# Where an attention loop takes its semaphores down, and which maxima it computes first

### What does this kernel compute?

```
xn = layernorm(x)                                   # x: 4 x 1024 x 128
q, k, v = heads(xn @ w_qkv.T)                       # 16 heads of 8 columns
attn = q @ k.T * 8**-0.5
attn += take(q @ rpe_k_table, clip(j - i, -31, 31) + 31)
attn += take(k @ rpe_q_table, clip(j - i, -31, 31) + 31)   # by rows of k
attn = softmax(attn)
out = attn @ v + segment_sum(attn by distance) @ rpe_v_table
x + out @ w_proj.T + b_proj + routed_ffn(xn)        # 64 experts, 6 per token
```

### What was edited?

Three things change together.

- The 19 instructions at the end of a pass go. A new `take` hangs the decrement on the third matmul of a chosen unit (`ins.then_inc(sem, -count)`); only those of `s1_read` and `s2_read` stay instructions of their own, in slots 11 and 14 of the odd head. Most waits that stood together ahead of an instruction are spread: some go behind the first matmul of a unit (`behind_first`, `behind_second`), that of the windows goes behind the scores (`quarter`). In slot 4 the product for the distances moves behind the second unit.
- In slot 1 the maxima come first: TensorE transposes `top` ahead of the first unit, and VectorE runs the maxima chain ahead of that unit's reduction.
- SyncE issues rows 0 and 2 of the maxima; the middle row is issued by ScalarE in slot 4, behind the copy `dq_e`.

```diff
@@ -507,7 +508,7 @@
                 if on(0):
 
                     sp.wait_ge(mparts_ready, h + 1)
-                    for n in range(3):
+                    for n in (0, 2):
                         sp.dma_start(Q2[ROW_M + n:ROW_M + n + 1, h % PAIR, :].rearrange("p (c j) -> p c j", j=TILE),
                                      mparts[:, n, :]).then_inc(mrow_in, 16)
...
-                wait(pe, sem_, value - per * gone[0])
-
+            seen, taken = Counter(), Counter()
+
+            def own(sem_, value):
+
+                if value > taken[sem_.name]:
+                    pe.wait_ge(sem_, value - taken[sem_.name])
+                    seen[sem_.name] = max(seen[sem_.name], value)
+
+            def take(ins, sem_, count):
+
+                if seen[sem_.name] - taken[sem_.name] >= count:
+                    ins.then_inc(sem_, -count)
+                    taken[sem_.name] += count
...
-                return bias(bank, half, J, r) or ins
-
-            def first_unit(h, u):
+                            issued.append(ins)
+                            if len(issued) == 1:
+                                behind_first()
+                if quarter is not None:
+                    quarter()
+                ins = bias(bank, half, J, r) or ins
+                ins.then_inc(ready, 1)
+                return issued[2]
...
+            def first_unit(h, u, behind_first):
+
+                def quarter():
+                    own(wt_in[u // 4], WINDOWS * (h + 1))
 
                 if u == 0:
-                    own(rows1_in, ROWS_IN * (h + 1), ROWS_IN)
-                if u % 4 == 0:
-                    own(wt_in[u // 4], WINDOWS * (h + 1), WINDOWS)
-                own(s1_read, SLOTS * h + u - 1, SLOTS)
-                scores(u % 2, u % 2, u // 2, h % PAIR, Q1, K1).then_inc(s1_ready, 1)
-
-            def second_unit(h, u):
+                    own(rows1_in, ROWS_IN * (h + 1))
+                own(s1_read, SLOTS * h + u - 1)
+                return scores(u % 2, u % 2, u // 2, h % PAIR, Q1, K1, s1_ready, behind_first,
+                              quarter if u in FIRST else None)
+
+            def second_unit(h, u, behind_first):
 
                 if u == 0:
-                    own(rows2_in, ROWS_IN * (h + 1), ROWS_IN)
-                    own(mrow_in, 48 * (h + 1), 48)
-                own(s2_read, SLOTS * h + u - 1, SLOTS)
-                scores(2 + u % 2, u % 2, u // 2, h % PAIR, Q2, K2).then_inc(s2_ready, 1)
+                    own(mrow_in, 48 * (h + 1))
+                own(s2_read, SLOTS * h + u - 1)
+                return scores(2 + u % 2, u % 2, u // 2, h % PAIR, Q2, K2, s2_ready, behind_first)
 
...
-                    if on(1):
-                        first_unit(h + 1, s)
                     if s == 1 and on(0):
 
-                        own(top_ready, h + 1, 1)
+                        own(top_ready, h + 1)
...
                         pe.transpose(PS[0:TILE, 6, 0:P], top[:, :], ident[:, :]).then_inc(top_psum, 1)
+
+                    def behind_first():
+
+                        if s == 4 and on(4):
+                            own(qd_in, TABLES * ((h + 4) // 2) + (TABLES if h % 2 else 32))
+                        if s == 6 and on(0):
+                            own(rows2_in, ROWS_IN * (h + 1))
+                        if s == 7 and on(3):
+                            own(ka_in, TABLES * ((h + 3) // 2) + (32 if h % 2 else TABLES))
+                        if s == 8 and on(0):
+                            own(v_ready, h + 1)
+                        if s == 12 and on(-1):
+                            own(toe_in, 16 * sum(fresh(k) for k in range(h)))
+                        if s == 13 and looped:
+                            pe.wait_ge(win_in[0], heads_done)
+
+                    def behind_second():
+
+                        if s == 4 and looped:
+                            pe.wait_ge(key_read, key_turn)
+                        if s == 7 and looped:
+                            pe.wait_ge(dq_copied, dq_turn)
+                        if s == 8 and on(0):
+                            own(o_copied, h - 1)
+                        if s == 13 and looped:
+                            pe.wait_ge(win_in[1], heads_done)
+
+                    if on(1):
+                        ins = first_unit(h + 1, s, behind_first)
+                        if s == 0:
+                            take(ins, wt_in[2], WINDOWS)
+                        if s == 1:
+                            take(ins, v_ready, 1)
...
+                    ins = None
+                    if s >= LAG and on(0):
+                        ins = second_unit(h, s - LAG, behind_second)
+                    elif s < LAG and on(-1):
+                        ins = second_unit(h - 1, s + SLOTS - LAG, behind_second)
+                    else:
+                        behind_second()
+                    if ins is not None:
+                        if s == 9:
+                            take(ins, wt_in[0], WINDOWS)
...
+                        if s == 15:
+                            take(ins, on_ready, 1)
                     if s == 4 and on(4):
 
-                        own(qd_in, TABLES * ((h + 4) // 2) + (TABLES if h % 2 else 32), TABLES // 2)
                         top_free(h + 1)
-                        if looped:
-                            pe.wait_ge(key_read, key_turn)
...
                         for a in range(2):
                             ins = mm(MISC[:, 512 * a:512 * a + 512], tabq[:, :], Qd[:, 512 * a:512 * a + 512])
                         ins.then_inc(dq_psum, 1)
-                    if s >= LAG and on(0):
-                        second_unit(h, s - LAG)
-                    if s < LAG and on(-1):
-                        second_unit(h - 1, s + SLOTS - LAG)
...
                     if s == 7 and on(3):
 
-                        if looped:
-                        own(dq_in, 16 * (h + 4), 16)
-                        own(ka_in, TABLES * ((h + 3) // 2) + (32 if h % 2 else TABLES), TABLES // 2)
+                        own(dq_in, 16 * (h + 4))
...
-                        if looped:
-                            for part in range(2):
-                                pe.wait_ge(win_in[part], heads_done)
-                        else:
-                        own(toe_in, 16 * sum(fresh(k) for k in range(h)), 8)
                         near()
...
+                    if s == 11 and looped and h % 2:
+                        pe.sem_inc(s1_read, -2 * SLOTS)
+                        taken[s1_read.name] += 2 * SLOTS
+                    if s == 14 and looped and h % 2:
+                        pe.sem_inc(s2_read, -2 * SLOTS)
+                        taken[s2_read.name] += 2 * SLOTS
...
                 with nc.Fori(0, n, engines=[pe.engine], hint_back_edge=True, head_slot={pe.engine: 0}):
                     iteration(h, True)
                     iteration(h + 1, True)
-                    pe.sem_inc(s1_read, -2 * SLOTS)
-                    pe.sem_inc(s2_read, -2 * SLOTS)
-                    pe.sem_inc(rows1_in, -2 * ROWS_IN)
-                    pe.sem_inc(rows2_in, -2 * ROWS_IN)
-                    for q in range(CHUNKS):
...
-                    pe.sem_inc(qd_in, -TABLES)
-                    pe.sem_inc(ka_in, -TABLES)
-                gone[0] += 2 * n
...
+                    if s == 4 and on(0):
+                        act.wait_ge(mparts_ready, h + 1)
+                        act.dma_start(Q2[ROW_M + 1:ROW_M + 2, c % PAIR, :].rearrange("p (c j) -> p c j", j=TILE),
+                                      mparts[:, 1, :]).then_inc(mrow_in, 16)
...
@@ -1525,12 +1605,6 @@
                         dve.drain()
                         wait(dve, top_psum, h)
                         dve.tensor_reduce(top[:, :], tops[:, h % 2, :, :].rearrange("p j c -> p c j"), AX.X, ALU.max).then_inc(top_ready, 1)
-                    if on(1):
-
-                        dve.wait_ge(s1_ready, SLOTS * (h + 1) + s + 1)
-                        dve.tensor_reduce(tops[:, (h + 1) % 2, s // 2, 16 * (s % 2):16 * (s % 2) + 16],
-                                          PS[:, s % 2, :].rearrange("p (c i) -> p c i", i=TILE), AX.X, ALU.max,
-                                          apply_transpose=True).then_inc(s1_read, 1)
                     if s == 1 and on(0):
...
                         dve.tensor_copy(mparts[:, 2, :], mx[:, 2, :]).then_inc(mparts_ready, 1)
+                    if on(1):
+
+                        dve.wait_ge(s1_ready, SLOTS * (h + 1) + s + 1)
+                        dve.tensor_reduce(tops[:, (h + 1) % 2, s // 2, 16 * (s % 2):16 * (s % 2) + 16],
+                                          PS[:, s % 2, :].rearrange("p (c i) -> p c i", i=TILE), AX.X, ALU.max,
+                                          apply_transpose=True).then_inc(s1_read, 1)
```

More of the change, by code:

```diff
@@ L20 @@
+from collections import Counter
 from contextlib import ExitStack
@@ L800, in lists_by_slot, with spans @@
                 ins.then_inc(lists_psum, 1)
```

(53 more changed lines are left out.)

57 lines of the change are left out of this document (35 added, 22 removed).

### What did one profiled run look like?

The page is one execution under the profiler, slowest core; times in us unless marked ns, Lnnn a source line. Parts: engine busy times, 40 slices in busy tenths (PEclk is TensorE's granted clock), DMA queues, the critical chain, the costliest instruction groups (busy, mean ns, idle before and its releaser), DMA issues.

```text
span 1844.8 us, 68738 instructions
## 1 busy us (share of the span) xinstructions
PE 1544.4 (84%) x29626; PEld 1013.3 (55%) x29626; DVE 1148.5 (62%) x2468; ACT 799.9 (43%) x1408; POOL 542.0 (29%) x555
## 2 busy tenths in 40 slices
PE   3385598898999998888989988988898898898887
PEld 2142355555665555555657655555555565565665
DVE  7274567766676666776744655656656566565662
ACT  2133145544454444444531444445544444454444
POOL 3153122222221122221333332333333333332332
PEclk9787569877787778887985777679979688787889
DMA  3764656755555555555664665556656556565552
GB/s 80 148 165 137 193 161 182 211 159 161 159 163 151 146 153 145 154 167 158 181 174 122 184 168 164 138 150 189 177 146 181 142 153 167 167 167 163 153 136 65
DMA packets 264394, 289.58 MB, mean 157 GB/s; under 512 B 45289, under 2 KB 195938, under 8 KB 264272
## 3 DMA queue, kind: packets, MB, share of 16 engines
q1 hardware_dynamic: 150400, 230.92, 42.7%
q10 hardware_dynamic: 102400, 50.35, 11.3%
q0 software_dynamic: 11472, 6.83, 2.7%
HBM read 173.84 MB, written 116.43 MB: 157 GB/s over the span
## 4 chain that ended last, share of the span: by engine, by line
PE 62%; DVE 16%; issue 7%; DMA 6%; SPq 5%; DVEq 2%; ACT 1%; POOL 0%; ACTq 0%; POOLq 0%
PE PS L726 54%; DVE tops L1531 8%; PE PS L1003 5%; DMA Q<-mparts 4%; DVE dq_s L1572 2%; SPq L431 1%; SPq L511 1%; DVEq L1543 1%; SPq L398 1%; PE PS L988 1%; DVE top L1527 1%; DVEq L1525 1%; SPq L443 1%; DVE KT L1463 1%; ACT PT L1201 0%
## 5 line engine op out<-in xcount | busy, mean ns | idle before, releaser
L1531 DVE TRANSPOSE_TENSOR_REDUCE tops<-PS 128x16 f32<-128x512 f32 x1024 | 702.4, 703 | 452.8 <-PE PS L726 438.2
L726 PE MATMUL PS<-Q,K 65*32 65x512 bf16 (+29 forms) x11904 | 769.1, 371 | 186.7 <-issue 81.5
L1201 ACT ACTIVATE PT<-PS 128x512 f32<-128x512 f32 x1024 | 595.7, 598 | 621.2 <-PE PS L726 617.6
L726 PEld LDWEIGHTS PS<-Q,K 65*32 65x32 bf16 (+1 forms) x11904 | 341.3, 110 | 435.2 <-issue 293.4
L667 POOL COPY WP<-PT 128x768 f32<-128x768 f32 x128 | 105.5, 824 | 982.4 <-PE PS L726 968.0
L726 PE MATMUL PS<-PT,Vst 128*9 128x256 f32 (+7 forms) x7552 | 385.2, 327 | 0.5 <-ACT PT L1201 0.5
L726 PE MATMUL PS<-WT,eye 96*32 96x96 bf16 (+2 forms) x4352 | 305.1, 226 | 0.0
L726 PEld LDWEIGHTS PS<-PT,Vst 128*9 128x9 f32 x7552 | 195.2, 102 | 79.7 <-issue 25.3
L726 PEld LDWEIGHTS PS<-WT,eye 96*32 96x32 bf16 x4352 | 197.1, 111 | 34.7 <-issue 7.9
L686 POOL TENSOR_TENSOR ajp<-dq_s,ajp 128x508 bf16<-128x508 f32 x128 | 149.1, 1165 | 10.5
L1003 PE MATMUL PS<-ident,dq_s 127*128 127x127 f32 x512 | 116.7, 371 | 12.7 <-DMA dq_s<-dq_d 10.0
(11 more groups left out here) (205 smaller groups left out, 1042.1 us busy)
## 6 DMA issues: line engine op xcount, KB each, us to landing
aj_d<-ajp SPq DMA_DIRECT2D x256, 192.0 KB
WT<-aj_d ACTq DMA_DIRECT2D x256, 192.0 KB, 3.1
dq_d<-dq_e SPq DMA_DIRECT2D x64, 512.0 KB, 4.6
dq_s<-dq_d SPq DMA_DIRECT2D x64, 512.0 KB
TOE<-toe_d SPq DMA_DIRECT2D x33, 768.0 KB, 6.9
Q<-q_img SPq DMA_DIRECT2D x128, 120.0 KB, 2.7
K<-k_img SPq DMA_DIRECT2D x128, 120.0 KB, 3.4
q_img<-PT SPq DMA_DIRECT2D x48, 128.0 KB, 2.4
```

What stands on the lines that cost most here:

```text
L726: return pe.matmul(o, l, r, start=start, stop=stop, skip_group_check=True)
L1201: act.activation(PT[:, TILE + N * J + 512 * half:TILE + N * J + 512 * half + 512], PS[:, 2 + u % 2, :], ACT.Exp).then_inc(s2_read, 1)
L1531: dve.tensor_reduce(tops[:, (h + 1) % 2, s // 2, 16 * (s % 2):16 * (s % 2) + 16], PS[:, s % 2, :].rearrange("p (c i) -> p c i", i=TILE), A ...
```

### How long did it take before?

| | |
|---|---|
| time, median of 3 runs | 1852.1 us (1845.82 to 1872.19) |
| profiled execution, own time | 1846.57 us |
| its span, first to last instruction | 1844.8 us |
| mean granted TensorE clock | 0.789 of full speed |
| TensorE matmul busy | 1544.4 us (84%) |
| VectorE busy | 1148.5 us (62%) |
| ScalarE busy | 799.9 us (43%) |

### What happened to the run time?

Run time went down by 5.5%.

The changed kernel takes **1742.9 us** (median of 10 runs, 1726.6 to 1773.7) where the kernel before took 1849.0 on the same chip: a ratio of **0.945** (95% interval 0.939 to 0.951). Times are medians of all runs; the ratios with an interval are taken over those within 1.5% of the kernel's fastest. The direction was forecast. The time lies in the range for 8 in 10 (1565 to 1820), but outside the forecast's own range (1600 to 1720): the gain is 106 us where 205 were forecast. The profiled execution took 1754.3 us, about 0.7% above the median.

The account below looks back on a forecast made before the run. TensorE was taken as the bound, held up by pauses at ends of passes and the clock falling behind them. 1846.6 - 237 (loops, head 26) + 32 (costs per head) = 1641.6, with factor 1.003 1647 us; 8-in-10 range 1565 to 1820.

Parts of the forecast that it names:

- The pauses go: Ends of passes: without the take-downs TensorE no longer stops 2.48 us at each of 27 ends, 67 us.
- The pass of the first loop, 39.0 us: First loop: a pass at full clock, 41.5 us, less its pause of 2.5; gain 124 us over 12 passes.
- The middle row, +0.4 us in every head: Second scores: ScalarE's row leaves when the copy starts, so unit 0 waits about 0.5 us; cost 0.4 us a head.
- Head 26, 10 us: Head behind the first loop's last end: 27.8 us at 0.57 against 18.3 at full clock, a gain of 10 us.
- take-downs on matmuls: TensorE: 31 decrements per pass carried by matmuls cost 0; upper bound 126 us.
- spread waits: TensorE: wait instructions moved apart gain 0 to 1.65 us a head, taken as 0.3.
- maxima first: VectorE and TensorE: unit 3 waits for its bank, unit 4 comes later; cost 0.4 us a head.
- No row wait is left: Odd heads, second loop: the row wait falls under 1.5 us, 75 us less, 1572 us; chance 0.12.
- The late middle row: Second scores: a 1.8 us stall in every head brings the clock down, 187 us back, 1834 us; chance 0.17.
- The clock falls anyhow: TensorE: pauses only coincide with the falls, so only their length is gained, 1817 us; chance 0.08.
- Slower: Second scores: the row behind slow windows stalls unit 0 by 4 us, 290 us back, 1937 us; chance 0.08.
- It does not do what it says: TensorE: a take-down on a matmul holds the sequencer like an instruction, about 1930 us; chance 0.03.

Follow-up runs that it names:

- e8: e6 with 18 counts of an unread semaphore put at each end of a pass, a pause of 2.33 us; 1772.4 us.
- e11: e6 with 10 semaphore instructions instead of 18 at each end of a pass, pauses of 1.1 us; 1609.9 us.
- e6: Take-downs on matmuls as in the change, maxima last on VectorE, all three rows on SyncE, table behind the rows; 1578.3 us.
- e1: The change's take-downs alone: VectorE's order and the middle row's place undone; 1684.8 us, ratio to before 0.914.
- e2: The whole change, but SyncE issues all three rows, the middle one included; 1692.8 us, ratio to before 0.918.
- e7: The kernel before, whole, with the table moved behind its three rows; 1798.1 us.
- e5: The whole change with all three rows on SyncE and the table behind them; 1601.4 us.
- e12: The whole change with ScalarE's middle row in slot 2 and the table behind SyncE's two rows; 1599.1 us, ratio to before 0.858.
- e10: e6 with the distance product ahead of the second unit in slot 4, as before the change; 1571.7 us, ratio to before 0.856.
- e4: The whole change, but VectorE reduces the first unit ahead of the maxima chain again; 1813.7 us, ratio to before 0.986.
- e9: The whole change, but ScalarE issues the middle row in slot 2 instead of 4, table still ahead of the rows; 1710.1 us, ratio to before 0.924.
- e3: The whole change with the table moved behind SyncE's rows 0 and 2; 1790.4 us, ratio to before 0.971.

### Why was the prediction right in direction and too high in gain?

**Right, with its size.** The pauses go, with their 2.48 us, and no idle time is left at the ends. That the clock falls because of them, and that this costs about three times their length, is what e8 and e11 show. The two take-downs left as instructions are hidden. Unit 3 waits for VectorE, 0.70 us, where unit 4 did. ScalarE's row leaves as the copy starts, 0.01 us behind it. Even heads wait 0.45 us (loop 1) and 0.73 us (loop 2) ahead of unit 0 where 0.5 was said, and take 19.1 us in loop 2 where 18.3 + 0.5 = 18.8 follows from its terms.

**Wrong: 113 us of the forecast** (1641.6 us for the profiled execution; it took 1754.3). That the time still lies in the range for 8 in 10 is partly luck: the range reached that far for a late row in even heads and for a clock that falls anyhow, and the time was lost in odd heads. Three terms of the sum make up the difference.

*The pass of the first loop, 39.0 us*, "since its heads at 1.00 have no long row wait". With the take-downs alone it is 20.5 + 22.8 = 43.3 us against the forecast 40.0 with costs: 12 x 3.3 = 40 us. Of the 3.3 us, 2.6 go when the table moves behind the rows (e6: 20.6 + 20.1 = 40.7). That the odd heads of that loop had short waits was not a property of the loop. Head 7 of the kernel before:

```profile
381.07 0.34 SPq L503 DMA_DIRECT2D TOE<-toe_d  x1
...
387.47 1.77 SPq L511 DMA_DIRECT2D Q<-mparts  x3
```

The even head ahead ran its last slots at 0.50, so the table left 6.4 us ahead of the rows and had landed by then. At 1.00 it leaves 2.1 us ahead of them, as in head 17 after the change:

```profile
599.36 0.50 SPq L504 DMA_DIRECT2D TOE<-toe_d  x1
...
601.44 1.19 SPq L512 DMA_DIRECT2D Q<-mparts  x2
...
604.26 0.53 ACTq L1323 DMA_DIRECT2D Q<-mparts  x1
...
609.44 0.62 PE L727 MATMUL PS<-Q,K 65*32 65x512 bf16 x6 [3.91 <-DMA Q<-mparts]
```

The slow clock had hidden the table. The prediction asked what is late next, but took the answer from passes in which the slow clock still stood ahead.

*The middle row, +0.4 us in every head.* That is its price in even heads. In odd heads it leaves 2.8 us behind SyncE's rows while the table is under way: the wait grows from 2.37 us (e1) to 3.37, and the stretch at 0.50 behind it is 17 us in 8 of the 15 odd heads of loop 2 (5 in e1), not 7. By the table of runs a pass of loop 2 takes 45.4 us with the whole change and 42.5 with the take-downs alone, one of loop 1 45.2 and 43.3: 15 x 2.9 + 12 x 1.9 = 66 us. (e2, with the middle row alone undone, puts its price at 50 us by the medians.) The bound that I gave for this case, a row behind a slow transfer, was put among the rivals and for even heads, where the table is not; for odd heads I priced none.

*Head 26, 10 us.* It took 28.07 us at 0.57, as before, behind a row wait of 5.5 us in head 25 instead of the end of a pass.

Together 40 + 66 + 10 = 116 us, where 113 were missing. Two steps under them fell as well. I kept the odd heads' wait as it was, because the 768 KB of `TOE` go ahead of the rows, and did not ask what a third row that leaves 2.8 us later does there. And the costs of 0.5 us a head came out near the mark for other reasons than mine: I had 0 for the take-downs on matmuls and a gain of 0.3 for the spread waits, and an undisturbed head took 0.4 us more (18.62 in e6 against 18.21 in e7), half of it by the product's new place; I had 0.4 for maxima first, and it cost 0.1 (e5 against e6).

**The rivals** turn up among the runs. "No row wait is left", 1572, is the whole change with the table out of the rows' way: e12 has no wait for rows left and takes 1599. e6 and e10 reach 1578 and 1572, but without the change's order on VectorE. The condition was not met by the change itself. The late middle row, 1834, is e4 (1814). "The clock falls anyhow" is refuted by e8 and e11. "Slower" and "It does not do what it says" did not come. The mean clock forecast above 0.9 came to 0.85 in the change and to 0.92 in e6.

**Open.** A clock at 0.50 with no pause ahead of it would make me wrong, I wrote. What comes near it are falls behind short pauses alone: going through the pauses of 0.6 to 1.0 us that began at 1.00 as I did for the kernel before, the clock fell behind 4 of 83 in the change, 12 of 78 in e9 and 10 of 76 in e12, against 1 of 75 in e6. In the loops these falls go with maxima first, not with ScalarE's queue: the change, e2, e3, e9 and e12 have 2 to 6 of them each, e2 with all rows on SyncE; no kernel with the maxima last has one, e4 with a row on ScalarE included. They come in heads where TensorE waits for `top` and then for unit 3's bank, as in head 9 of e12, whose clock stands at 0.50 for 23.9 us behind the second wait:

```profile
420.51 0.29 PE L981 MATMUL PS<-ident,top 128*32 128x128 f32 x1 [0.72 <-DVE top L1607]
...
423.02 1.05 PE L727 MATMUL PS<-Q,K 65*32 65x512 bf16 x12 [0.69 <-DVE tops L1626]
```

In e6 the second of these waits is ahead of unit 4, comes 0.9 us later and takes 0.60 us. These falls make the longer heads of e12's loop 1. It is not the whole cause: e5 has maxima first and the same two waits, and no such fall.

### What carries over to other kernels?

A pause on TensorE is to be priced with what the clock does behind it: here 2.3 us cost 7.2 and 1.1 us cost 1.2, so sequencer work that can't be removed is better split into short pieces under the sequencer's lead. Small DMAs that the next matmul waits for go ahead of a large one, all of them; with the table ahead of one row of 2 KB the change took 1790 us, with all three rows ahead of it 1599 to 1601. And a transfer that is hidden under slow work is not hidden once that work is fast: for each cover that a change takes away, look for the transfer that was issued early only because of it.

### What did the runs show of the hardware?

- Behind pauses that began at the full clock: over the kernel before, the change and the 12 experiments, it fell behind 214 of 228 pauses of 2.2 us or more, and behind 5 of 59 of 1.0 to 1.2 us; of those in between, behind about two in three. A lone wait in an odd head was followed by 3.4 to 17.1 us at 0.50; I had counted on about 7.
- A DMA issue on ScalarE's queue does not wait for the instruction ahead of it in the program to end: it left 0.01 us after the copy of 1.02 us had started (1306.55 and 1306.56).
- A row of 2 KB issued about 1.6 us behind a transfer of 768 KB on another queue took 5.2 us until its reader started, and its pieces started only when the large transfer's had ended (e3); without that transfer it took about 2.
- 14 semaphore decrements carried by matmuls, with spread waits, cost 0.2 us a head (e7 against e10); as an instruction of its own one took 0.15 us of the sequencer.
